# Inverse row sums of attention, turned in 32x32 blocks on their way to a row layout

## The edit

The inverses are written to the first 8 of 32 columns of a tile, whose other columns are filled with 1.0 once. VectorE transposes it in 32x32 blocks. The block of 32 partitions k then has the sum s of its 32 rows on partition 32k + s. All 128x32 elements are stored to DRAM. The broadcast load takes from each of the four blocks its first 8 rows, which are 256 adjacent elements (1 KB). In SBUF the inverses of 32 query rows are adjacent, where before adjacent query rows were 8 elements apart; the multiply reads them in that order. The transpose waits for the reciprocal through a semaphore of its own.

```diff
+    BLOCK = 32
-        row_inv = sb("row_inv", [P, 2, TT * H])
-        inv_row = sb("inv_row", [P, 2, P, TT * H])
+        row_inv = sb("row_inv", [P, 2, BLOCK])
+        row_inv_t = sb("row_inv_t", [P, 2, BLOCK])
+        inv_row = sb("inv_row", [P, 2, P // BLOCK, TT * H * BLOCK])
+        row_inverted = sem("row_inverted")
...
-        inverse_rows = nc.dram_tensor("inverse_rows", (2, P, TT * H), F32, kind="Internal").ap()
+        inverse_rows = nc.dram_tensor("inverse_rows", (2, P, BLOCK), F32, kind="Internal").ap()
...
                 sp.wait_ge(inv_ready, n + 1)
-                sp.dma_start(inverse_rows[g % 2], row_inv[:, g % 2]).then_inc(inv_stored, 16)
+                sp.dma_start(inverse_rows[g % 2], row_inv_t[:, g % 2]).then_inc(inv_stored, 16)
                 sp.wait_ge(inv_stored, n * 16 + 16)
-                row = inverse_rows[g % 2].rearrange("q s -> (q s)").unsqueeze(0).broadcast_to([P, P * TT * H])
-                sp.dma_start(inv_row[:, g % 2].rearrange("p q s -> p (q s)"), row).then_inc(inv_loaded, 16)
+                rows = inverse_rows[g % 2].rearrange("(k s) q -> k (s q)", s=BLOCK)[:, 0:TT * H * BLOCK]
+                sp.dma_start(inv_row[:, g % 2], rows.unsqueeze(0).broadcast_to([P, P // BLOCK, TT * H * BLOCK])
+                             ).then_inc(inv_loaded, 16)
...
+            def fill_unused():
+                dve.memset(row_inv[:], 1.0)
...
             def invert_sums(it, g):
                 n = it * G + g
                 dve.wait_ge(p_exp, n * TT + 2)
-                dve.reciprocal(row_inv[:, g % 2], row_sum[:, g % 2].rearrange("p t h -> p (t h)")).then_inc(inv_ready, 1)
+                dve.reciprocal(row_inv[:, g % 2, 0:TT * H], row_sum[:, g % 2].rearrange("p t h -> p (t h)")
+                               ).then_inc(row_inverted, 1)
+                dve.wait_ge(row_inverted, n + 1)
+                dve.transpose(row_inv_t[:, g % 2], row_inv[:, g % 2]).then_inc(inv_ready, 1)
...
                 for t in tiles:
                     dve.wait_ge(o_full, n * TT + t + 1)
-                    dve.tensor_tensor(heads_t[:, t], tp[(5 * g + 3 + t) % 2].rearrange("p (h q) -> p h q", h=H),
-                                      inv_row[:, g % 2].rearrange("p q (t h) -> p t h q", t=TT)[:, t], ALU.mult
+                    dve.tensor_tensor(heads_t[:, t].rearrange("p h (k q) -> p h k q", q=BLOCK),
+                                      tp[(5 * g + 3 + t) % 2].rearrange("p (h k q) -> p h k q", h=H, q=BLOCK),
+                                      inv_row[:, g % 2].rearrange("p k (t h q) -> p t h k q", t=TT, h=H)[:, t], ALU.mult
                                       ).then_inc(o_scaled, 1)
...
             def first_batch():
+                fill_unused()
                 variances(0)
```

More of the change, by code:

```diff
@@ L184, in layer_program @@
         places = [stage[:], wd[:, 0].rearrange("p r m -> p (r m)"), wd[:, 1].rearrange("p r m -> p (r m)"),
-                  inv_row[:, 0].rearrange("p q s -> p (q s)"), inv_row[:, 1].rearrange("p q s -> p (q s)"),
+                  inv_row[:, 0].rearrange("p k s -> p (k s)"), inv_row[:, 1].rearrange("p k s -> p (k s)"),
                   mag[:].rearrange("p r t -> p (r t)"), hid[:].rearrange("p r t -> p (r t)"),
```

## The computation

```python
xn = layernorm(x)
q = rope(einsum('bim,ghmd->bghid', xn, w_aq)) * D ** -0.25
k = rope(einsum('bim,gmd->bgid', xn, w_ak)) * D ** -0.25
v = einsum('bim,gmd->bgid', xn, w_av)
s = einsum('bghid,bgjd->bghij', q, k)            # causal mask on s
p = softmax(s, axis=-1)                          # exp(s - max) / row sum
o = einsum('bghij,bgjd->bghid', p, v)
attn = einsum('bghid,ghdm->bim', o, w_ao)
h = silu(xn @ w_gate) * (xn @ w_up)              # keep the 2 largest |h| of every 4
out = x + attn + sparsify_2to4(h) @ w_down
```

## Where the time went without the edit

| | |
|---|---|
| time, median of 3 runs | 337.29 us (336.16 to 337.74) |
| time of the profiled execution | 337.77 us |
| its span | 336.0 us |
| mean granted TensorE clock | 0.979 of full |
| TensorE matmul busy | 303.6 us (90%) |
| VectorE busy | 274.5 us (82%) |
| ScalarE busy | 187.3 us (56%) |
| GpSimd busy | 152.7 us (45%) |
| load of the inverse rows, issue to landing | 3.7 us median, 512 KB, 16 times |
| store of the inverses, issue to landing | 1.4 us median, 16 times |

### One profiled run, no edit

How to read it: one execution, slowest core, us unless ns; L and a number is a source line. 1 busy time by engine, 2 the same in 40 slices (tenths; PEclk the granted TensorE clock), 3 DMA queues, 4 the chain that set the end, 5 groups by cost and what they waited for, 6 DMA issues and landing times.

```text
span 336.0 us, 6088 instructions
## 1 busy us (share of the span) xinstructions
PE 303.6 (90%) x2132; PEld 278.1 (83%) x2132; DVE 274.5 (82%) x432; ACT 187.3 (56%) x455; POOL 152.7 (45%) x115
## 2 busy tenths in 40 slices
PE   1849999499989999989999999989999999989795
PEld 0749789499978998979988998979988998978784
DVE  4698887958999696987999696987999696987851
ACT  3838986547542566476552566476552566476521
POOL 0797797334375434334175434334174534334022
PEclk9978999789999999999999999999999999999999
DMA  7955132302000210013000210013000110023010
GB/s 234 357 142 189 64 126 73 117 2 62 2 0 3 63 66 0 2 63 94 0 0 0 62 63 0 0 63 94 0 0 0 62 63 0 0 63 94 2 63 31
DMA packets 17086, 19.52 MB, mean 58 GB/s; under 512 B 2992, under 2 KB 13744, under 8 KB 17072
## 3 DMA queue, kind: packets, MB, share of 16 engines
q1 hardware_dynamic: 17072, 19.34, 18.4%
HBM read 18.22 MB, written 1.11 MB: 58 GB/s over the span
## 4 chain that ended last, share of the span: by engine, by line
PE 32%; issue 27%; POOL 20%; DVE 16%; ACT 2%; DMA 2%; POOLq 0%; SPq 0%; DVEq 0%; ACTq 0%
PE banks L896 8%; PE banks L898 7%; PE banks L897 7%; POOL ot_lo L366 5%; POOL qt L349 5%; PE banks L1038 4%; POOL kt L349 3%; POOL kt_lo L355 3%; DVE heads_t L713 2%; POOL q L360 2%; DVE rot L669 2%; PE banks L1001 2%; DMA ident<-in_identity_dram 2%; DVE rot L668 1%; DVE qt L670 1%
## 5 line engine op out<-in xcount | busy, mean ns | idle before, releaser
L349 POOL TENSOR_TENSOR qt<-qt,rot 128x512 f32<-128x512 f32 x32 | 41.5, 1297 | 67.0 <-DVE qt L670 66.8
L366 POOL TENSOR_TENSOR ot_lo<-heads_t,ot_hi 128x512 fp32r<-128x512 f32 x32 | 41.6, 1312 | 60.4 <-ACT ot_hi L473 60.4
L466 ACT CAST pt_hi<-banks 128x512 fp32r<-128x512 f32 x48 | 28.1, 589 | 31.8 <-PE banks L1001 31.3
L713 DVE TENSOR_TENSOR heads_t<-banks,inv_row 128x512 f32<-128x512 f32 x32 | 36.5, 1152 | 5.7 <-PE banks L898 5.7
L896 PE MATMUL banks<-wo_hi,ot_hi 128*128 128x256 f32 x128 | 37.4, 292 | 1.8 <-POOL ot_lo L366 1.8
L896 PE MATMUL banks<-xt_hi,wq_hi 128*128 128x256 f32 x128 | 37.5, 293 | 0.5 <-DVE kt L670 0.5
L720 DVE TENSOR_TENSOR hid<-banks,hid 128x256 f32<-128x256 f32 x32 | 13.6, 424 | 29.5 <-ACT hid L480 29.4
L445 ACT ACTIVATE p<-banks,neg_max 128x128 f32<-128x128 f32 x64 | 22.6, 367 | 25.8 <-DVE neg_max L682 25.7
L898 PE MATMUL banks<-wo_hi,ot_lo 128*128 128x256 f32 x128 | 36.0, 281 | 0.0
L897 PE MATMUL banks<-wo_lo,ot_hi 128*128 128x256 f32 x128 | 36.0, 281 | 0.0
L897 PE MATMUL banks<-xt_lo,wq_hi 128*128 128x256 f32 x128 | 36.0, 281 | 0.0
(11 more groups left out here) (118 smaller groups left out, 951.6 us busy)
## 6 DMA issues: line engine op xcount, KB each, us to landing
inv_row<-inverse_rows SPq DMA_DIRECT2D x16, 512.0 KB, 3.7
x_sb<-in_L_attn_x_dram SPq DMA_DIRECT2D x4, 256.0 KB, 6.8
wd<-in_L_ffn_w_gate_dram SPq DMA_DIRECT2D x2, 512.0 KB, 6.1
inv_row<-in_L_attn_w_aq_dram SPq DMA_DIRECT2D x2, 512.0 KB, 6.5
wd<-in_L_ffn_w_down_dram SPq DMA_DIRECT2D x1, 1024.0 KB, 4.9
stage<-in_L_attn_w_ao_dram SPq DMA_DIRECT2D x2, 512.0 KB, 3.5
out_dram<-x_sb SPq DMA_DIRECT2D x4, 256.0 KB, 4.1
p<-in_L_attn_w_ak_dram SPq DMA_DIRECT2D x1, 512.0 KB, 3.9
```

The source lines that it names most:

```text
L349: pool.tensor_tensor(target, target, rot[:, i], ALU.add).then_inc(rope_done, 1)
L366: pool.tensor_tensor(ot_lo[:, t], heads_t[:, t], ot_hi[:, t].bitcast(F32), ALU.subtract).then_inc(o_ready, 1)
L713: dve.tensor_tensor(heads_t[:, t], tp[(5 * g + 3 + t) % 2].rearrange("p (h q) -> p h q", h=H), inv_row[:, g % 2].rearrange("p q (t h) -> p ...
```

## Timing with the edit

Run time went down by 1.5%.

The changed kernel takes 332.0 us (median of 4 runs, 331.6 to 332.3) against 337.2 us before: a ratio of 0.985 with a 95% interval of 0.982 to 0.988, so 5.2 us or 1.5% faster. The profiled span went from 336.0 to 330.3 us.

A forecast was written before the change was run, and what follows sets the result against it. The prediction took TensorE to bound the repeated part (busy 67.75 of 70 us). Gains of 0.9 in the last chain, 0.7 before the loop, 1.2 in it and 0.3 at its exit, together 3.1 us, took 337.3 to 334.2 (331.9 to 336.8).

The forecast's parts named there:

- the term ahead of the loop: TensorE's wait before the loop: loses about 0.7 of its 4.2 us, since two multiplies and one inversion stand ahead of it.
- the loop's term: TensorE's waits in the loop: perhaps 0.4 us less a batch in three batches, 1.2 us.
- The multiply falls to about 690 ns: VectorE's multiply by the inverse sums: from 1152 to about 690 ns with runs of 32, 0.46 us less, 32 times, 14.8 us.
- The rival that it is slow for another reason: Multiply stays near 1.15 us, leaving only transposes and later rows: about 338.2 us; no chance of its own given.
- A transpose costs 0.2 us and 0.05 for its wait: VectorE's added transpose of a 128x32 tile: 0.2 us plus about 0.05 for its wait, 4 us in 16.
- The tail gains 0.9 us by two multiplies and 0.3 by the backlog: After the loop: two multiplies in the last chain give 0.9 us, the backlog at the loop's exit 0.3.
- The later rows of inverses and the load in four pieces do not show: Inverse rows delayed some 0.3 us by the later store, transfer in four 1 KB pieces a partition: neither should show.

## Review

### Why the prediction came out as it did

Main cause: VectorE's multiply of the weighed values by the inverse sums read its second operand in steps of 32 bytes and took 1152 ns for 128x512; read from adjacent elements it takes 679 ns. The kernel before with nothing changed but adjacent reads (which meet the wrong queries and serve for the time alone) took 331.5 us against 337.3. The rest of the change costs time: the turned layout with the old step of the reads took 339.5 us. The prediction named this mechanism and the direction, and its 334.2 us is 2.2 us above the measured 332.0, which lies at the low edge of its range of 331.9 to 336.8. Term by term the prediction's 3.1 us were 0.7 ahead of the loop, 1.2 in it and 1.2 behind it; the two profiled spans differ by 0.2, 2.96 and 1.70 there, and by 0.8 us ahead of all this that the change did not make. So the time fell inside the range though the term ahead of the loop had the wrong mechanism and the loop's term was less than half of what was measured.

- **The multiply falls to about 690 ns: right.** 679 ns. The rival that it is slow for another reason fell: the same operation on the same buffer took 680 ns with adjacent reads, 1080 with a step of 16 bytes, 1160 with the old step behind the transposes.
- **A transpose costs 0.2 us and 0.05 for its wait: right.** It takes 211 ns, and the operation behind the reciprocal starts 0.36 us after the reciprocal's start, 0.11 before. The sum counted one of them on the path, ahead of the loop. In the loop, two of the four inversions of a batch stand in runs of VectorE that TensorE waits for. Adjacent reads alone bring a batch of the loop from 75.56 to 74.20 us; with the transposes it is 74.8, and that stays so when the inverse rows arrive early. So 0.6 us a batch is given back. With the transposes, and the load in one piece, TensorE fell 0.3 us behind the kernel with adjacent reads alone at the products that follow the inversion of group 3, and 0.3 more at those that follow that of group 1; at the other two inversions it lost nothing.
- **The loop gains 0.4 us a batch, 1.2 in all: this term was sized wrong.** It gained 0.8 us net a batch, and 0.6 once at its entry, where TensorE's wait of 0.66 us for the low part of the scaled heads vanished: 2.96 us over the three batches. In the kernel before TensorE waits in each batch 0.33 us for the low part of the probabilities and 0.94 for the queries' products. Ahead of each, VectorE works without a pause from a pair of multiplies on, so up to 0.94 us, twice 0.47, arrives at the wait. The first wait was shorter than that and vanished. The second fell to 0.47 with the transposes and to 0.19 without. The prediction took most of it for hidden, since VectorE was busy only 60.71 of 70 us, and did not follow the work back from these waits. Which multiplies count was measured: adjacent reads in groups 0 and 2 alone bring the batch to 74.25 us, nearly all there is; in groups 1 and 3 alone it stays at 75.6.
- **The tail gains 0.9 us by two multiplies and 0.3 by the backlog: near, and low.** The stretch from the loop's last multiply to the last residual went from 25.98 to 24.28 us, 1.7. TensorE's waits there went from 2.50, 0.57 and 0.57 us to 2.13, 0.27 and none, which is 1.24; the rest is in no single wait.
- **The wait ahead of the loop loses 0.7 of 4.2 us: wrong.** It rose to 4.6 us, and that stretch gained 0.2 us. The two shorter multiplies and the inversion do stand ahead of it, but behind them VectorE works on operands in SBUF while GpSimd does too, and the two exclude each other: an addition of 128x512 bf16 takes 0.41 us with GpSimd idle and 2.61 beside GpSimd's subtraction, 0.3 us behind whose end it ends. Where VectorE comes to such an operation while GpSimd is at work, GpSimd sets its end. With adjacent reads alone, VectorE came to the comparison behind the second multiply 0.43 us earlier, but that took 2.01 us, not 1.57, and ended as late as before, 6.84 us after the start of the run's first multiply against 6.83. So the shorter multiplies brought nothing there: the wait was 4.2 us with them and without. The transpose comes behind that comparison, and its 0.25 us did arrive at the wait: it was 4.6 and 4.7 us in the two kernels with transposes and this order of GpSimd. By the Trainium skill (SBUF — State Buffer, Who interferes with whom) a VectorE instruction with two inputs in SBUF contends with a GpSimd instruction that reads SBUF; the trace agrees, 2.61 against 0.41 us. With GpSimd's two operations there exchanged, the wait was 3.9 us.
- **The later rows of inverses and the load in four pieces do not show: right in the result.** The load lands in 5.0 us, not 3.7, and VectorE waits some 2.0 us for it over the run. With the load in one piece it landed in 3.6 and VectorE did not wait, and a batch took 74.77 us all the same. With the transposes and the old slow reads it was not hidden: VectorE waited 1.5 us for the rows in one batch, and TensorE 0.96 us for the late multiply.
- **0.8 us that the sum did not hold** lie between the start and the first multiply, in the profiled runs. They are not the change's: the kernel before with adjacent reads in groups 1 and 3 alone has nothing changed up to there but starts its first multiply at 47.09 us, where the kernel before had 48.39 and the changed one 47.58. The medians, 5.2 us apart, hold less of it than the spans, 5.7 apart.

### What to carry to other kernels

When two VectorE operations of one shape differ in time, compare their access patterns first: reading one fp32 operand in steps of 16 bytes cost 59% more here and in steps of 32 bytes 69% more, and a transpose of 0.2 us for each two multiplies was a good price for adjacency. To size the gain, do not scale by the engine's busy share: go back from each wait of the bounding engine through the run of work that ends it, and count every shortened (and every added) operation up to the first pause. Where that run holds operations on SBUF beside a busy GpSimd, the gain can end there: ahead of the loop, where VectorE came to them with GpSimd at work, it was lost whole, and a transpose added behind that point still cost its time. In the loop VectorE also meets GpSimd, and yet adjacent reads took 0.75 of at most 0.94 us off TensorE's longest wait in a batch.

### What the runs showed of the hardware

TensorE's granted clock fell to its lower level, half speed (1.2 of 2.4 GHz), at its wait of some 4 us ahead of the loop in every profiled run, during the wait or within 1 us of its end. After the loop it fell in some runs and not in others, and the length of the wait does not tell which. Stretches of the kernel with adjacent reads alone (columns: stretch, length, TensorE, weight loads, VectorE, ScalarE, GpSimd busy, granted clock, DMA share, GB/s), whose wait there was 2.1 us:

```profile
306.00:307.00 1.00, 1.00 (x11) 1.00 (x10) 0.96 (x4) 0.56 (x2) 0.00 (x0) 0.96 0.07 16
307.00:308.00 1.00, 1.00 (x7) 1.00 (x6) 0.97 (x3) 1.00 (x6) 0.00 (x0) 0.50 0.00 0
...
309.00:310.00 1.00, 1.00 (x5) 0.81 (x5) 0.95 (x5) 0.00 (x0) 0.00 (x0) 0.50 0.00 0
310.00:311.00 1.00, 1.00 (x9) 1.00 (x9) 1.00 (x2) 0.44 (x1) 0.00 (x0) 0.83 0.08 4
```

and of the changed kernel, after a wait of 2.13 us:

```profile
309.00:310.00 1.00, 1.00 (x11) 1.00 (x10) 0.97 (x3) 0.89 (x3) 0.00 (x0) 1.00 0.06 16
310.00:311.00 1.00, 1.00 (x8) 0.87 (x8) 0.93 (x4) 1.00 (x7) 0.00 (x0) 1.00 0.00 0
```

From the last multiply in the loop to the last residual the first took 26.3 us and the second 24.3, with the same work to do there but for one transpose more in the second. One program also differs from run to run: the kernel before took from 335.5 us at a mean clock of 0.988 to 338.2 at 0.979. The clock is not all of it, as another run took 338.1 us at 0.985. That spread, 2.7 us, is half of the gain measured here, so kernels that differ by less than a microsecond were told apart by their loop's period in the trace and not by their medians.
